# A residual sum in the dense stage of a graph network kernel: two products added in PSUM in place of a GpSimd addition

## The diff under test

The sum inside the final product.

GpSimd's addition and the buffer sT go. The final product of each of the four 128-column pieces becomes two products into the same PSUM region, the first of xT and the second of the second layer's result, which adds to the first. The buffer of that result, g1, gets a second copy per tile, so that it can stay until the product has read it. The load of x into a buffer waits for the final product of the step that used it, where it waited for the addition.

```diff
-        g = [[sb(f"g{n}{j}", [P, 512]) for j in range(2)] for n in range(2)]
-        sT = [sb(f"sT{j}", [P, 512]) for j in range(2)]
+        g0 = [sb(f"g0{j}", [P, 512]) for j in range(2)]
+        g1 = [[sb(f"g1{h}{j}", [P, 512]) for j in range(2)] for h in range(2)]
...
                         for j in range(2):
                             after_apart(sp, s_h[0][j], s.k - 3, v.s_passed)
-                            after_apart(sp, s_sT[j], s.k - 3, v.s_passed)
+                            after_apart(sp, s_fp[j], s.k - 3, v.s_passed)
...
-                def residual(s, j):
-                    if s.runs():
-                        after(pool, s_x[s.rest], 16 * s.quarter + 16)
-                        after(pool, s_y[1][j], s.k + 1)
-                        after(pool, s_fp[j], s.k)
-                        nc.gpsimd.tensor_tensor(sT[j][:, :], g[1][j][:, :], xT[s.rest][:, j, :], ALU.add).then_inc(s_sT[j], 1)
-
                 def body(s):
                     gather(s)
-                    residual(s.back(2), 1)
-                    residual(s.back(2), 0)
...
                 def final(s, j):
                     if s.runs():
-                        after(pe, s_sT[j], s.k + 1)
+                        after(pe, s_y[1][j], s.k + 1)
                         after(pe, s_x1[j], s.k)
                         after(pe, s_o[j], s.k)
                         for m in range(4):
-                            z = nc.tensor.matmul(pf[j][:, m * P:(m + 1) * P], sT[j][:, m * P:(m + 1) * P], w("cbd"),
-                                                 start=True, stop=True)
+                            at = slice(m * P, (m + 1) * P)
+                            nc.tensor.matmul(pf[j][:, at], xT[s.rest][:, j, at], w("cbd"), start=True, stop=False)
+                            z = nc.tensor.matmul(pf[j][:, at], g1[s.odd][j][:, at], w("cbd"), start=False, stop=True)
                         z.then_inc(s_fp[j], 1)
...
-                        after(dve, (s_y[0], s_sT)[n][j], s.k)
-                        nc.vector.tensor_scalar(g[n][j][:, :], b[n][j][:, :], gain[n][0], gain[n][1], ALU.mult, ALU.add
+                        after(dve, *((s_y[0][j], s.k) if n == 0 else (s_fp[j], s.k - 1)))
+                        nc.vector.tensor_scalar((g0[j] if n == 0 else g1[s.odd][j])[:, :], b[n][j][:, :], gain[n][0], gain[n][1], ALU.mult, ALU.add
                                                 ).then_inc(s_g[n][j], 1)
...
-                        to = y1[s.odd][j] if n == 0 else g[1][j]
-                        nc.vector.scalar_tensor_tensor(out=to[:, :], in0=a[n][j][:, :], scalar=1.0, in1=g[n][j][:, :],
+                        to, line_of = (y1[s.odd][j], g0[j]) if n == 0 else (g1[s.odd][j], g1[s.odd][j])
+                        nc.vector.scalar_tensor_tensor(out=to[:, :], in0=a[n][j][:, :], scalar=1.0, in1=line_of[:, :],
                                                        op0=ALU.min, op1=ALU.max).then_inc(s_y[n][j], 1)
```

More of the change, by code:

```diff
@@ L524, in dense_and_gather @@
             pair(n) for n in "s_is s_id s_xe s_xd s_yst s_xst s_ost".split())
-        s_yp, s_yr, s_sT, s_fp, s_fq, s_red, s_x1, s_o = (
-            pair(n) for n in "s_yp s_yr s_sT s_fp s_fq s_red s_x1 s_o".split())
+        s_yp, s_yr, s_fp, s_fq, s_red, s_x1, s_o = (
+            pair(n) for n in "s_yp s_yr s_fp s_fq s_red s_x1 s_o".split())
         s_h, s_sq, s_var, s_lv, s_rs, s_u, s_e, s_g, s_y = (
```

## The program it belongs to

```python
def _L0_gnn_ref(h, edge_index, W1, ..., ln2_g, ln2_b):
    x = _gat_conv(h, src, dst, W1, a1_src, a1_dst, b1, HEADS, 16, True)
    x = jax.nn.elu(_layer_norm(x, ln1_g, ln1_b))
    z = _gat_conv(x, src, dst, W2, a2_src, a2_dst, b2, 1, OUT_DIM, False)
    return jax.nn.elu(_layer_norm(z, ln2_g, ln2_b))
...
x = _layernorm(x + _L0_gnn_ref(x, edge_index, ...), axis=-1)
x = _layernorm(x + _L1_gnn_ref(x, edge_attr_64, ...), axis=-1)
```

## Where the time went without the edit

| what | value |
|---|---|
| time, median of 3 (lowest to highest) | 2218.34 us (2217.67 to 2219.43) |
| the profiled execution: span | 2219.0 us |
| share of the span busy: TensorE, VectorE, ScalarE, GpSimd | 63%, 61%, 45%, 68% |
| residual sums on GpSimd | 98, 122.5 us |

### Profiler output for the unedited kernel

One profiled execution on the slowest core, in us unless ns is written; L12 is line 12 of the kernel. 1 busy time (PEld: TensorE's weight loads), 2 busy tenths in 40 slices (PEclk: granted clock), 3 DMA queues, 4 the chain that ended last, 5 costly groups with the idle time before them and its releaser, 6 DMA issues. The chain is left out here.

```text
span 2219.0 us, 31158 instructions
## 1 busy us (share of the span) xinstructions
PE 1386.9 (63%) x5773; PEld 935.6 (42%) x5773; DVE 1351.0 (61%) x2688; ACT 993.4 (45%) x2420; POOL 1511.0 (68%) x1474
## 2 busy tenths in 40 slices
PE   3999899999988167777623233677773444444442
PEld 2555555555554135555412222454552333333332
DVE  2899899999989656655400001789883544444443
ACT  1899899899988134444311111344441111111110
POOL 2677788788775026666767775377776777777776
PEclk8999999999999555555555555577675555555555
DMA  2466666666665401111111111122221212222221
GB/s 74 137 187 183 177 185 187 176 190 181 191 170 167 154 22 36 39 40 42 33 21 27 26 26 19 44 65 70 69 70 39 43 46 51 48 48 51 50 48 33
DMA packets 221594, 192.21 MB, mean 87 GB/s; under 512 B 132931, under 2 KB 146101, under 8 KB 221450
## 3 DMA queue, kind: packets, MB, share of 16 engines
q1 hardware_dynamic: 177658, 150.33, 22.1%
q0 software_dynamic: 43904, 41.54, 9.1%
HBM read 91.86 MB, written 109.58 MB: 91 GB/s over the span
## 5 line engine op out<-in xcount | busy, mean ns | idle before, releaser
L1119 POOL DMA_INDIRECT y_table<-yrow_a,ilast_a x196 | 202.4, 1033 | 188.9 <-ACT yrow_a L1163 136.7
L1237 PE MATMUL bank<-wts,msg_a 128*64 128x128 f32 x588 | 144.0, 395 | 269.6 <-DVE msg_a L1789 251.0
L1467 POOL DMA_INDIRECT x_table<-xrow_a,ilast_a x196 | 206.0, 1051 | 111.7 <-issue 58.0
L603 POOL DMA_INDIRECT xe<-xs,isrc x196 | 201.8, 1029 | 106.1 <-issue 85.7
L1249 DVE TENSOR_TENSOR_SCAN run_a<-keep_a,run_a,bank 64x512 f32<-64x512 f32 x144 | 183.0, 1271 | 114.1 <-PE bank L1237 108.7
L603 POOL DMA_INDIRECT xe<-xt,idst x196 | 200.5, 1023 | 65.2 <-issue 65.2
L1672 POOL DMA_INDIRECT out<-orow_a,ilast_a x196 | 203.3, 1037 | 60.2 <-issue 60.2
L1662 POOL DMA_INDIRECT gx_a<-x_table,isrc_a x196 | 188.8, 963 | 70.4 <-issue 59.4
L1344 POOL DMA_INDIRECT got_g<-y_table,isrc_g x196 | 185.6, 947 | 72.6 <-issue 61.6
L637 PE MATMUL bank<-a,wts 128*128 128x512 f32 x392 | 215.0, 631 | 16.2 <-ACT b L721 14.1
L1237 PEld LDWEIGHTS bank<-wts,msg_a 128*64 128x64 f32 x588 | 86.4, 159 | 318.2 <-issue 274.4
(11 more groups left out here) (207 smaller groups left out, 3538.8 us busy)
## 6 DMA issues: line engine op xcount, KB each, us to landing
xT<-x SPq DMA_DIRECT2D x49, 512.0 KB
y_table<-yrow SPq DMA_DIRECT2D x98, 256.0 KB
out<-orow SPq DMA_DIRECT2D x98, 256.0 KB
x_table<-x1row SPq DMA_DIRECT2D x98, 256.0 KB
keep_a<-same_d SPq DMA_DIRECT2D x147, 128.0 KB
xd_d<-xe SPq DMA_DIRECT2D x98, 64.0 KB
ea_s<-ea SPq DMA_DIRECT2D x1, 6272.0 KB, 21.7
xd_a<-xd_d SPq DMA_DIRECT2D x49, 128.0 KB
```

The costliest lines, as they stand in the source:

```text
L603: pool.indirect_dma_start(xe[s.odd][:, t, n * ROW:(n + 1) * ROW], None, rows, bass.IndirectOffsetOnAxis(ap=i[s.odd][:, t:t + 1], axis=0)). ...
L1119: pool.indirect_dma_start(v.y_table, bass.IndirectOffsetOnAxis(ap=ilast[s.odd][:, t:t + 1], axis=0), yrow[s.odd][:, t, :], None, bounds_ch ...
L1237: z = nc.tensor.transpose(bank[s.odd][0:C, t * P:(t + 1) * P], msg[s.odd][:, t, :], v.ident)
L1467: pool.indirect_dma_start(v.x1_table, bass.IndirectOffsetOnAxis(ap=ilast[s.odd][:, t:t + 1], axis=0), xrow[s.odd][:, t, :], None, bounds_c ...
```

## Measured

Slower: a run takes 2.5% more time than it did.

| what | before | changed |
|---|---|---|
| time, median of 4 runs (lowest to highest) | 2218.43 us (2217.67 to 2219.43) | 2276.11 us (2273.76 to 2279.02) |
| ratio, 95% interval | | 1.0254 [1.0237, 1.0271] |
| a step of the dense stage, mean from 150 to 690 us | 13.64 us | 14.91 us |

What follows compares the result with a forecast made beforehand. TensorE's in-order queue was taken to bound the dense stage: 11.8 us plus 1.78 added gives 13.6, with remaining stalls about 13.8 us a step, 0.7 x 49 = 35 us more. Expected 2253 us, between 2236 and 2278.

Steps and rivals of the forecast that it cites:

- The products were forecast at 1.78 us a step: TensorE's queue in the dense stage: eight more products a step, 2 x 0.89 = 1.78 us, all in order.
- The floor of 13.6 us a step: Dense stage: TensorE's 11.8 us plus 1.78 added, so no step under 13.6 us; 24 us over 49 steps.
- The mis-sized term: TensorE's stalls, 1.3 us of a 13.09 us step: variance stall and part of gather stall stay, step about 13.8 us.
- the dense stage alone: The change was said to act only in the dense stage, from about 70 to 730 us, 49 steps.
- the forecast's range: Whole kernel: 2253 us expected, between 2236 and 2278; slower by over 0.2% given 0.91.
- if the index loads have landed: Condition, in the dense stage, for gathers to start up to about 0.9 us sooner without GpSimd's additions.
- GpSimd's full list: GpSimd nearly full in the dense stage; removing 2.49 us a step starts gathers up to about 0.9 us sooner.
- The second copy of the second layer's result and the later release of x were to cost no wait: Dense stage buffers: double g1 and the later release of xT should cost no wait.

## Review

### Why the prediction was right in direction and too small in size

The main cause is what was forecast: the second product of each 128-column piece adds 16 instructions to TensorE in each of the 49 steps of the dense stage. TensorE takes them one after the other at 0.11 us, and its queue, with what it waits for, sets the step. Left out of the changed kernel alone, these products give back 49.7 of the 57.7 us (2276.11 to 2226.40); put into the kernel before alone, with GpSimd's additions kept, they cost 52 us (2218.97 to 2270.50). With the index loads moved ahead in SyncE's order, so that TensorE does not wait for gathered rows, they alone cost 84 us (2180.63 without the product of x, 2264.74 with it), 1.76 us a step.

- The products were forecast at 1.78 us a step, all of it in TensorE's order. The trace of the changed kernel shows 1.79. That step held. The Trainium skill, in "FP8 and Floating Point Precision", section "TensorE Precision Notes", says that a true float32 product makes four passes through the array. The trace agrees: the two instructions of one 128 x 128 product start 0.223 us ahead of the next product at the granted 2.4 GHz, 535 cycles for 128 columns or 4.2 a column.
- The floor of 13.6 us a step, TensorE's old 11.8 us and the added 1.78, held too (14.91 measured). No kernel came near such a sum: with early index loads a step took 12.87 us where it was 11.8 and 14.63 where it was 13.6, about 1.0 us above it with the added products and without them. Of this 0.42 us (15.6 us in 37 steps, with them) is a wait for ScalarE's logarithm, which the change doesn't touch; the rest lies in short late starts that no run here took apart.
- The mis-sized term is what is left of TensorE's stalls. The forecast took one step of 13.09 us as the step of before, found 1.3 us of stalls in it, let 1.1 of them go, and came to 13.8 us, 0.7 more. The mean step of before was 13.64 us, with 1.8 us above TensorE's work. After the change it was 14.91, with 1.3 left (14.91 - 13.6), where 0.2 had been forecast. So 0.5 us of the added 1.78 was won back, nearly all of it at the gathered rows (a wait of 0.8 us a step before, 0.4 after), and the loss was 1.27 us a step where 0.7 had been said. The time rose by 57.7 us where 35 had been said. Nor does the dense stage alone make the difference, as the forecast had it: that stage is 62.1 us longer in the profiled executions, and the rest of the kernel was 9.0 us shorter there, for a reason that no run shows. With the stage's loss alone the time would have been about 2280 us, just above the 2278 that closed the forecast's range; that it came out below is luck.
- That the gathers could start earlier "if the index loads have landed" was named as a condition and then not priced. They had not landed. GpSimd, freed of 2.49 us a step, waited 4.3 us a step ahead of its first gather. The indices are asked for in SyncE's order behind a store that waits for VectorE, which waits for TensorE's transposes; so the freed time could not move the gathers ahead. Moving only the index loads took TensorE's wait for gathered rows away, from 12.9 us to none between 150 and 690 us.
- GpSimd's full list, from which up to 0.9 us was to be gained, was not the bound that counted: with its additions kept and the index loads early, the kernel of before took 2186.36 us, 1.5% less, and taking the additions out of that, without the added products, gave 2180.63, not told apart by the intervals, with the same step of 12.87 us.
- The second copy of the second layer's result and the later release of x were to cost no wait. That step failed. With the product of x left out, the rest of the change takes work away, and yet the kernel is 0.4% slower than before (ratio 1.004 [1.002, 1.006]), its dense stage ends 13.7 us later, and TensorE's wait for gathered rows is 43.1 us where it was 32.8. With the products doubled in the kernel before, which keeps the early release, that wait fell to 1.7 us, a step took 14.66 us and the stage ended 12.9 us earlier than in the changed kernel, where the wait stayed at 12.9 us. What differs in the traces is the load of x, which now waits for the final products and is issued 4.1 us ahead of the second index load, 8.2 us before; the first gather follows the index load after 3.8 us, 3.1 us before. That the late load of x slows the index loads is argued from this and not shown: with the load of x put right behind the index loads, and the product of x left out, the interval was 3.0 us again, but single steps took up to 18.0 us and the kernel 2234.47 us, against 2226.40 in the old order.

### What to carry to other kernels

Moving work from an engine that looks full to one that sets the pace costs up to its whole price on the second: 1.76 of 1.79 us a step here once no gather was late, and less only where it filled a wait. It gives back only what the first engine's next instruction really waits for. Before counting on freed time, follow the next instruction of the freed engine to the transfer that releases it: here two index loads of 2 KB, queued behind an unrelated store, were worth 33 us in the kernel before (2218.97 to 2186.36), and GpSimd's 2.49 us a step nothing that can be measured. When a buffer is released by a later engine, look at what its next load then stands ahead of in the issuing queue. Take a mean over many steps for a floor, since a single step of an unrolled loop can be 0.5 us off (13.09 against a mean of 13.64).

The Trainium skill, in "DMA: Bandwidth & Descriptors", section "Rules for kernel authors", advises to issue a transfer early and to wait for it late. The trace agrees: the first gather started 2.9 to 3.8 us (medians of the kernels with the old order of index loads) after the issue of its second index load, and issuing that load earlier was worth 1.5% before the change and 0.5% after it.

### What the runs showed that was not expected

The idle time ahead of a step's first gather is put down by the profile to ScalarE's copy or to TensorE's transposes (156 us in the changed kernel), though the kernel with earlier index loads shows that transfers stood behind it; only by that experiment could it be read. Steps are uneven where the gathers bind (13.0 to 15.9 us in the kernel before), while they alternate between 14.56 and 14.69 us in the changed kernel with early index loads, where TensorE and ScalarE set them. And of two kernels with the same products on TensorE, the one with more work on GpSimd ended its dense stage 12.9 us earlier; the later load of x, which goes with the change, is the likely reason.
